# Four-layer transformer block on one core: first layer reordered at both ends, fold pieces placed early, first quantised chunk summed one step later

**Trace summary.** One profiled execution on the slowest core, in us unless ns is written; L12 is line 12 of the kernel. 1 busy time (PEld: TensorE's weight loads), 2 busy tenths in 40 slices (PEclk: granted clock), 3 DMA queues, 4 the chain that ended last, 5 costly groups with the idle time before them and its releaser, 6 DMA issues. The chain is left out here.

```text
span 1114.4 us, 16415 instructions
## 1 busy us (share of the span) xinstructions
PE 906.2 (81%) x5434; PEld 574.3 (52%) x5434; DVE 606.9 (54%) x1308; ACT 361.5 (32%) x790; POOL 374.6 (34%) x450
## 2 busy tenths in 40 slices
PE   4699887999997678987999897993999886999500
PEld 2555543565654565654477453442657654777300
DVE  3878512676679653463675301112577485777533
ACT  2345542323321343542333311220333234666200
POOL 1135561222223373230033233003023304777376
PEclk9899996999999798998999998996899998999855
DMA  8000005211000100006000776765300096776343
GB/s 289 1 1 1 1 1 188 75 36 40 1 1 0 66 1 1 1 25 230 1 1 1 325 277 238 288 217 180 100 1 1 21 427 260 200 205 202 118 123 113
DMA packets 40497, 118.59 MB, mean 106 GB/s; under 512 B 7648, under 2 KB 25888, under 8 KB 37856
## 3 DMA queue, kind: packets, MB, share of 16 engines
q1 hardware_dynamic: 29024, 76.90, 19.3%
q0 software_dynamic: 7104, 19.41, 6.5%
q10 hardware_dynamic: 4288, 21.25, 4.9%
HBM read 102.32 MB, written 15.20 MB: 105 GB/s over the span
## 5 line engine op out<-in xcount | busy, mean ns | idle before, releaser
L1906 POOL DMA_INDIRECT g_pairs<-xd,moe_tok x80 | 78.7, 983 | 63.2 <-DVE moe_tok L2277 39.1
L1559 PE MATMUL fold_q_ps<-L1q_XT,L1q_M 128*128 128x512 f32 x192 | 93.9, 618 | 1.0 <-PEq L187 1.0
L1669 DVE TENSOR_TENSOR g_pairs<-fold_q_ps,L1q_tab 128x512 f32<-128x512 f32 x96 | 59.5, 682 | 31.3 <-PE fold_q_ps L1559 31.3
L2043 PE MATMUL moe_ps<-f_wb,moe_hT 128*64 x256 | 63.8, 379 | 1.1 <-ACT moe_hT L2168 0.8
L294 PE MATMUL L_u_ps<-L_wffn,L_fT 128*128 128x512 f32 x128 | 61.1, 612 | 0.0
L1710 POOL TENSOR_TENSOR fold_step<-fold_minus_q,fold_sc 128x512 bf16<-128x512 bf16 x12 | 13.9, 1155 | 138.8 <-DVE fold_minus_q L1691 138.8
L1912 POOL DMA_INDIRECT L3w_xn<-ys,moe_slot x48 | 45.4, 947 | 31.3 <-DMA ys<-g_pairs 17.0
L1559 PEld LDWEIGHTS fold_q_ps<-L1q_XT,L1q_M 128*128 128x128 f32 x192 | 35.4, 195 | 34.2 <-issue 33.8
L988 POOL TENSOR_TENSOR lat_E<-lat_E,lat_total 128x1024 f32<-128x1024 f32 x14 | 26.7, 1908 | 74.1 <-DVE lat_total L1028 74.1
L2025 PE MATMUL moe_ps<-f_wa,moe_xT 128*64 x96 | 45.5, 618 | 0.3 <-DMA moe_wa_second<-in_L_wa 0.3
L2028 PE MATMUL moe_ps<-moe_wa_second,moe_xT 128*64 128x512 f32 x96 | 45.5, 619 | 0.0
(11 more groups left out here) (391 smaller groups left out, 2298.2 us busy)
## 6 DMA issues: line engine op xcount, KB each, us to landing
moe_wa_second<-in_L_wa SPq DMA_DIRECT2D x12, 1024.0 KB, 4.9
ys<-g_pairs SPq DMA_DIRECT2D x80, 128.0 KB
g_pairs<-in_L_wa SPq DMA_DIRECT2D x8, 768.0 KB, 8.2
lat_more<-in_L_wa SPq DMA_DIRECT2D x8, 768.0 KB, 6.7
L2w_XT<-in_L_wb SPq DMA_DIRECT2D x12, 512.0 KB, 5.6
f_wb<-in_L_wb ACTq DMA_DIRECT2D x1, 4096.0 KB, 36.5
fold_wa<-in_L_wa SPq DMA_DIRECT2D x3, 896.0 KB, 4.7
L_wffn<-in_L_w ACTq DMA_DIRECT2D x1, 2048.0 KB, 10.4
```

The lines of the kernel that those rows point to most:

```text
L1559: mm = nc.tensor.matmul(q_ps[:, n % 2, x, :], F.M[:, g % 2, ic, x, c * P:(c + 1) * P], XT[:, ic, half * BANK:(half + 1) * BANK], start=ic ...
L1669: return nc.vector.tensor_tensor(dst.rearrange("p (b t) -> p b t", b=2), q_ps[:, p, x, :].rearrange("p (b t) -> p b t", b=2), F.tab[:, c, ...
L1906: nc.gpsimd.indirect_dma_start(out=x[:, n % R, :], out_offset=None, in_=xd, in_offset=bass.IndirectOffsetOnAxis(ap=tok[:, n:n + 1], axis=0 ...
L2043: nc.tensor.matmul(y_ps[0:SUB, n % 2, 0:D], hT[:, n % 2, c, 0:SUB], wb[:, bass.ds(experts[n], 1), c, :].rearrange("p e o -> p (e o)"), sta ...
```

**Starting point.**

| | before |
|---|---|
| median of 3 runs | 1117.64 us |
| profiled execution, its own time | 1116.17 us |
| profiled execution, span | 1114.4 us |
| TensorE (PE) busy, share of the span | 906.2 us, 81% |
| VectorE (DVE) busy | 606.9 us, 54% |
| ScalarE (ACT) busy | 361.5 us, 32% |
| GpSimd (POOL) busy | 374.6 us, 34% |
| TensorE busy in 26 to 40 us / 40 to 80 us / 80 to 120 us | 9.75 / 33.47 / 36.67 us |
| VectorE busy in the same three stretches | 11.41 / 31.70 / 32.08 us |
| TensorE busy in 160 to 170, 170 to 180, 180 to 190 us | 6.85 / 7.50 / 5.37 us |
| TensorE busy in 220 to 340 us | 118.48 us |

**Reference program.**

```python
x = x + _L0_xattn_ref(_layernorm(x), ctx_512, Wq, Wkv_expand, Wout)      # 16 heads, causal, 64 keys per batch
x = x + _L0_ffn_ref(_layernorm(x), wg, W, b)                            # 8 experts, top 1
x = x + _L1_xattn_ref(_layernorm(x), ctx_512, Wq, w_kc_q, w_kc_kv, W_qr, W_kr, Wo)   # latent attention with rope
x = x + _L1_ffn_ref(_layernorm(x), w_gate_up, w_proj)                   # ternary-quantised weights
...                                                                     # layers 2 and 3, not touched by the change
def _L0_xattn_ref(q, latent_kv, Wq, Wkv_expand, Wout):
    qp = q @ Wq.T
    k, v = jnp.split(latent_kv @ Wkv_expand.T, 2, axis=-1)
    ...
    scores = jnp.where(causal, jnp.einsum('bhqd,bhkd->bhqk', qh, kh) * inv_sqrt_d, finfo.min)
    out = jnp.einsum('bhqk,bhkd->bhqd', softmax(scores), vh)
    ...
def _L0_ffn_ref(x, wg, W, b):
    probs = softmax(xt @ wg); idx = argmax(probs)
    expert_out = jnp.einsum('nh,eoh->neo', xt, W) + b[None]
    return einsum('ne,neo->no', one_hot(idx) * gate, expert_out)
def ternary_quant(w, g=64):
    scale = jnp.clip(jnp.mean(jnp.abs(w_g), axis=-1, keepdims=True), 1e-08, None)
    q = jnp.clip(jnp.round(w_g / scale), -1, 1)
    return q * scale
```

**Modification.** It touches layer 0 and the roped scores of layer 1; the arithmetic is the same apart from the order in which the terms of the last tile are added.

- Ahead of step 0: the loads of layer 0's own constants get semaphores of their own. The first tile is turned and projected between the keys and the values. Its scores come before the value matmuls. The keys of batch 0 alone are spread (VectorE, both halves) before the scores; the other batches and the values are spread by VectorE after the first shift. The rope of the context moves from VectorE to GpSimd, its three copies from VectorE to ScalarE.
- Pieces 0 to 7 move from steps 8 to 11 into steps 1 and 2, and use the experts' PSUM banks (`early`), which nothing else uses before step 3. Piece 8 stands at the end of step 10, pieces 9 and 10 at the end of step 11.
- The terms of the last tile are added by VectorE in seven additions of 128x256, each as soon as its experts' terms are kept, in place of GpSimd's additions.
- Layer 1: the sum of chunk 0 (and its quantisation) moves from step 0 to step 1. The other chunks stay in steps 2, 4, ..., 22.

```diff
+        early = u_ps[:].rearrange("p a e o -> p a (e o)")
+        FIRST_PIECES = {1: (0, 1, 2, 3), 2: (4, 5, 6, 7)}
+        LATE_PIECES = {10: (8,), 11: (9, 10)}
...
                 def score(t):
...
+                    if t == 0:
+                        pe.wait_ge(kbd0, 1)
+                    elif t == 2:
+                        pe.wait_ge(kbd0, 2)
+                        pe.wait_ge(kbd1, 1)
...
-                pe.wait_ge(ctx_loaded, 32)
-                pe.wait_ge(w_loaded, 64)
+                pe.wait_ge(ctx_loaded, 16)
+                pe.wait_ge(rope_loaded, 32)
                 for c in range(2):
                     mm = nc.tensor.transpose(u_ps[0:DC, 0, 0, c * P:(c + 1) * P], ctx2[:, c, :], G.ident[:])
                 mm.then_inc(ctx_turned, 1)
+                turn_x(0)
                 pe.wait_ge(ctx_kept, 1)
+                pe.wait_ge(w_loaded, 64)
...
                 mm.then_inc(kv_made, 1)
+                project(0)
+                pe.wait_ge(rows, 1)
+                for c in range(2):
+                    mm = nc.tensor.transpose(u_ps[:, 0, 1, c * P:(c + 1) * P], dup[:, c].rearrange("p a d -> p (a d)"), G.ident[:])
+                mm.then_inc(ctx_turned, 1)
+                score(0)
                 for b in range(NB):
...
-                pe.wait_ge(v_kept, 1)
-                turn_x(0)
-                project(0)
-                pe.wait_ge(kbd0, 1)
-                pe.wait_ge(kbd1, 1)
-                score(0)
                 for i in range(LAST):
...
-                    if i in (10, 11, 12):
-                        piece(2 * i - 16 + (i > 10))
-                    if i == 12:
-                        piece(10)
+                    for k in FIRST_PIECES.get(i, ())[:2]:
+                        piece(k, early)
...
-                    if i in (8, 9):
-                        piece(2 * i - 16)
...
-                    if i in (8, 9, 10):
-                        piece(2 * i - 15)
...
-                    if i in (10, 11):
-                        piece(6 if i == 10 else 8)
+                    for k in FIRST_PIECES.get(i, ())[2:]:
+                        piece(k, early)
...
+                    for k in LATE_PIECES.get(i, ()):
+                        piece(k, aux)
...
+                def add_terms(t):
+                    w, x = terms[:, t % 2], G.X[:, t, :]
...
+                    nc.vector.tensor_tensor(w[:, 6, :], w[:, 6, :], w[:, 7, :], ALU.add).then_inc(folded, 1)
+                    dve.wait_ge(folded, 6)
+                    nc.vector.tensor_tensor(x, x, w[:, 6, :], ALU.add).then_inc(summed, 1)
...
                     if live(i):
                         shift(i)
+                    if i == 0:
+                        keep_values()
+                        for b in range(1, NB):
+                            ins = spread_keys(0, b)
+                        ins.then_inc(kbd0, 1)
...
     GROUPS, STEPS, PIECES, CHUNKS = 4, 6, 11, 12
+    CHUNK_AT = {1: 0, **{2 * k: k for k in range(1, 12)}}
...
                         project(g, st, 0)
-                        if n % 2 == 0:
-                            total(n // 2)
+                        if n in CHUNK_AT:
+                            total(CHUNK_AT[n])
+                        summing = n // 2 + 1 if n else 0
```

More of the change, by code:

```diff
@@ L189, in _ @@
             def _(sp):
-                sp.dma_start(ctx2[:], a["ctx_512"].rearrange("(c p) d -> p c d", p=P)).then_inc(ctx_loaded, 16)
+                sp.dma_start(ctx2[:], a["ctx_512"].rearrange("(c p) d -> p c d", p=P)).then_inc(rope_loaded, 16)
+                sp.dma_start(rope[:], a["c_rope_k"].rearrange("c p d -> p c d")).then_inc(rope_loaded, 16)
                 sp.dma_start(G.ident[:], a["c_ident"]).then_inc(ctx_loaded, 16)
@@ L193, in _ @@
                 sp.dma_start(G.X[:, 0:2, :], x[:, 0:2, :]).then_inc(x0_loaded, 16)
-                sp.dma_start(rope[:], a["c_rope_k"].rearrange("c p d -> p c d")).then_inc(misc_loaded, 16)
-                sp.dma_start(causal[:], a["c_causal"]).then_inc(misc_loaded, 16)
+                sp.dma_start(causal[:], a["c_causal"]).then_inc(causal_loaded, 16)
                 sp.dma_start(G.X[:, 2:NT, :], x[:, 2:NT, :]).then_inc(x_loaded, 16)
+                sp.dma_start(F.wa, a["L1_wa"][0]).then_inc(l1_loaded, 16)
+                sp.dma_start(F.wkr[0:DC], a["L1_wb"][0, :, 0:2 * P]).then_inc(l1_loaded, 16)
+                sp.dma_start(F.wkr[DC:P, 0:P], a["L1_wb"][0, :, 2 * P:3 * P]).then_inc(l1_loaded, 16)
+                sp.dma_start(bias[:], a["L0_b"]).then_inc(misc_loaded, 16)
                 for dst, name in ((G.tri, "c_tri"), (G.iota, "c_iota"), (G.count32, "c_count")):
@@ L243, in turn_p @@
                     need(pe, b_kept, t - 2)
+                    if t == 0:
+                        pe.wait_ge(v_kept, 1)
                     for j in range(HP):
@@ L283, in rate @@
                         pe.wait_ge(q_kept, 3)
+                        pe.wait_ge(router_loaded, 16)
                     for c in range(KC):
@@ L290, in expert_pair @@
                     if n == 0:
-                        pe.wait_ge(ffn_loaded, 32)
+                        pe.wait_ge(ffn_loaded, 16)
+                        pe.wait_ge(piece_kept, 8)
                     need(pe, u_kept, n - 1)
@@ L317, in turn_next, with piece @@
                     mm.then_inc(n_turned, 1)
-                def piece(i):
+                def piece(i, into):
                     if i == 0:
-                        pe.wait_ge(l1_loaded, 64)
+                        pe.wait_ge(l1_loaded, 48)
+                        pe.wait_ge(ctx_kept, 2)
+                    elif i == 8:
                         pe.wait_ge(shifted, NT)
                     need(pe, piece_kept, i)
-                    fold_piece(nc, G, F, aux, i, F.wa, [F.wkr[0:DC, 0:P], F.wkr[0:DC, P:2 * P], F.wkr[DC:P, 0:P]]).then_inc(piece_made, 1)
-                pe.wait_ge(ctx_loaded, 32)
-                pe.wait_ge(w_loaded, 64)
+                    fold_piece(nc, G, F, into, i, F.wa, [F.wkr[0:DC, 0:P], F.wkr[0:DC, P:2 * P], F.wkr[DC:P, 0:P]]).then_inc(piece_made, 1)
+                pe.wait_ge(ctx_loaded, 16)
+                pe.wait_ge(rope_loaded, 32)
                 for c in range(2):
@@ L407, in turned, with keep_piece @@
                     return ps.rearrange("p (c x) -> p c x", c=KC)
-                def keep_piece(i):
+                def keep_piece(i, come):
                     act.wait_ge(piece_made, i + 1)
-                    keep_folded_piece(nc, F, aux, 0, i).then_inc(piece_kept, 1)
+                    keep_folded_piece(nc, F, come, 0, i).then_inc(piece_kept, 1)
                 def spread(t, i):
@@ L424, in _ @@
                 keep(G.ctxT[:], u_ps[0:DC, 0, 0, :], ctx_turned, 1, ctx_kept)
+                keep(xT[:, 0], turned(a_ps[:, 0:D]), x_turned, 1, x_kept)
+                keep(qT[:, 0], turned(b_ps[:, 0:D]), q_made, 1, q_kept)
                 act.wait_ge(w_loaded, 64)
@@ L427, in _ @@
                 for h in range(8):
-                    ins = nc.scalar.activation(kbd[:, 1, :, h, :], kvT[:, 1, :].rearrange("p (b l) -> p b l", b=NB), ACT.Copy, scale=mask[:, h:h + 1])
+                    ins = nc.scalar.activation(kbd[:, 1, 1:NB, h, :], kvT[:, 1, HL:].rearrange("p (b l) -> p b l", b=NB - 1), ACT.Copy, scale=mask[:, h:h + 1])
                 ins.then_inc(kbd1, 1)
-                keep(xT[:, 0], turned(a_ps[:, 0:D]), x_turned, 1, x_kept)
-                keep(qT[:, 0], turned(b_ps[:, 0:D]), q_made, 1, q_kept)
+                act.wait_ge(ctx_turned, 2)
+                nc.scalar.copy(G.kT[:], u_ps[:, 0, 1, :])
+                v = u_ps[:, 0, 1, :].rearrange("p (b l) -> p b l", b=NB)
+                act.wait_ge(cleared, 1)
+                nc.scalar.copy(G.kbd[0:DC, :, 0:HL], v[0:DC])
+                nc.scalar.copy(G.kbd[DC:P, :, HL:2 * HL], v[DC:P]).then_inc(ctx_kept, 1)
                 for i in range(LAST):
@@ L438, in _ @@
                         keep(xT[:, (i + 1) % 2], turned(a_ps[:, 0:D]), x_turned, i + 2, x_kept)
[L439 to L442, removed]
+                    for k in FIRST_PIECES.get(i, ())[:2]:
+                        keep_piece(k, early)
                     if live(i - 5):
@@ L471, in _ @@
                         spread(i - 3, 3)
-                    if i in (10, 11):
-                        keep_piece(6 if i == 10 else 8)
+                    for k in FIRST_PIECES.get(i, ())[2:]:
+                        keep_piece(k, early)
                     if live(i - 2):
@@ L476, in _ @@
                         keep(combT[:, i % 2, :], b_ps[:, P:2 * P], c_turned, i - 1, c_kept)
+                    for k in LATE_PIECES.get(i, ()):
+                        keep_piece(k, aux)
             @block.gpsimd
@@ L487, in _, with finish_rows @@
                 link = Chain(pool)
+                hd = DC // 2
+                cos = rope[:, 0:1, :].to_broadcast([P, 2, DC])
+                pool.wait_ge(rope_loaded, 32)
+                nc.gpsimd.tensor_copy(half[:, :, 0:hd], ctx2[:, :, hd:DC])
```

(84 more changed lines are left out.)

41 lines of the change are left out of this document (19 added, 22 removed).

**Outcome.** Faster: a run takes 0.7% less time than it did.

The changed kernel takes 1109.22 us (median of 8 runs, 1103.25 to 1115.98) against 1117.55 us (median of 8 runs, 1115.75 to 1123.48). The ratio is 0.993, 95% interval 0.9905 to 0.9955: 0.7% faster, 8.3 us, about half of the 16 us that were forecast.

A forecast was written before the change was run, and what follows sets the result against it. The prediction took the kernel, where the change acts, as bound by chains at both ends of layer 0 and by TensorE between. Start 4.5, steps 8 to 10 5, tail 4 and layer 1 2.5 sum to 16 us: 1102 us, range 1094 to 1110.

The forecast's parts named there:

- about 4 us less: End of layer 0, after the last expert matmul: piece 8 up first and sums on VectorE leave about 9.5 us, 4 less.
- another 2.5 us back: Start of layer 0: pieces 0 to 7 fill steps 1 and 2, whose scores have little slack, giving back 2.5 us.
- four pieces no longer stand between the expert matmuls, about 5 us: Layer 0, steps 8 to 10: four pieces leave the expert matmuls, saving 0.8 + 0.8 + 1.3 + 2.3, about 5 us.
- 2.5 us stay: Start of layer 1: of TensorE's 4.38 us idle for the first chunk, 2.5 us remain as gain after load and scale waits.

**Why the prediction was right on the side and off by half.**

The time fell as forecast, and 1109.22 us is just inside the range of 1094 to 1110. But 16 us were forecast and 8.3 measured, and the likeliest class, faster by over 1%, did not come: the kernel is 0.7% faster. That the number fell inside the range is in part luck: the same kernel gave 1110.37 us in a second set of ten runs, and three of the four steps of the sum failed while the fourth came out larger than forecast.

**The main cause of the gain** is the reordered start of layer 0. With all the pieces back in their old late places and the rest of the change kept, VectorE began its reduce over the scores of tile 3 7.2 us earlier than before the change, and layer 1 began 9.3 us earlier. In the changed kernel these leads were 1.5 and 8.0 us. So the early pieces took 5.7 us from the start and gave 5.4 back in the tail of layer 0 (from the end of the last expert matmul to the beginning of layer 1). Moving them gained nothing that the times show: 1108.34 us with the pieces late, 1110.37 for the whole change on the same chip, intervals overlapping. The sum by stages below books this trade as a small start and a large tail. No run put the start back alone.

**The tail: the step "about 4 us less" was undersized.** The tail fell from 13.6 to 7.2 us, 6.4 us. It takes both parts of the change: with the pieces back in their late places this stretch took 12.6 us, with the sum of the last tile back on GpSimd 9.9. I had read three pieces in series behind the last expert matmul of the kernel before. There are five, 2.3 us apart (3.1 for the last), and the change leaves three.

**The start: the step "another 2.5 us back" for the early pieces was mis-sized.** I had said: VectorE's first causal mask 10 us earlier, 3.3 us of spreading behind it, 2.5 us for the pieces, net 4.5 (these add up to 4.2). The mask came 11.6 us earlier, and 9.8 to 10.7 in three other executions with the same start; the spreading cost 3.2. The pieces cost 7.0, seen by running the changed kernel with the pieces late: from the first mask to the reduce of tile 3 it took 31.5 us instead of 38.5. I had counted their TensorE time against 1.5 to 2.7 us of slack and let the rest be absorbed. 4.8 us of the 7.0 came in every execution with early pieces: their matmuls and the waits for their copies, 0.57 us and more each, stand between the scores that VectorE wants. The other 2.1 us came with the lower clock. In the profiled changed kernel the granted clock was 0.79 in 30 to 40 us; in three other executions with the same pieces it was 0.96 to 1.00, and they took 36.3 to 36.4 us. TensorE had just waited 3.3 us for VectorE, and the first two groups of four piece matmuls took 1.49 and 1.65 us, not 0.81.

**Steps 8 to 10: the step "four pieces no longer stand between the expert matmuls, about 5 us" failed.** From the reduce of tile 3 to the last expert matmul the time was 107.3 us before and after, and 105.7 and 105.9 in two other executions without the pieces there; with the pieces back it was 106.2. Six pieces left these steps, the four that I had priced and two that had stood where TensorE waits for VectorE. Without those two the waits grew (from 1.72 to 2.37 us in one place, 1.90 to 2.55 in the next). The granted clock fell from 1.00 to 0.83 and from 0.83 to 0.66 in the windows of 120 to 130 and 140 to 150 us. Four expert matmuls behind the first wait took 3.23 us in place of 1.88; behind the second they had been slow before, 3.33 us, and took 3.62. With filler matmuls, whose results nothing reads, put into the same two places the clock stayed at 1.00, both groups took 1.88 us and the stretch took 102.6 us: 3.1 to 4.7 us less, nearly the 5 us that I had forecast for taking work out. The Trainium skill says in "TensorE: Matmul & The Clock Gate" (What's actually happening) that "the default state is throttled, and activity releases the throttle". This trace agrees: 1.88 us for four expert matmuls behind filler, 3.23 and 3.62 behind a wait.

**Layer 1: the step "2.5 us stay" had the wrong sign.** This was the later sum of the first quantised chunk. The wait of 4.4 us for that chunk went, but the scale of the second chunk waits until GpSimd has finished the first, 3.9 us on VectorE and 3.2 us on TensorE, and TensorE waited 3.3 us for the fold weights, which come 7 us after layer 1 begins. I had named both and priced them at about 2 us together, the 4.4 less the 2.5. From the first projection of layer 1 to the ropes of its fourth step the kernel before took 35.9 us; six executions with the chunk in the second step took 35.9 to 39.4 us, mean 37.1. The changed kernel with the chunk back in the first step took 34.8 there and 1106.05 us in all, against 1110.37 for the change on the same chip, intervals overlapping. The later chunk alone in the kernel before took 37.2 us there, and the time did not differ (1117.68 against 1119.01 us).

**The sum as measured:** 1.5 (start) + 0.05 (steps 3 to 10) + 6.4 (tail) - 3.4 (layer 1) = 4.6 us at the end of layer 1's ropes in one execution, 7.2 in another, where layer 1 lost 0.6.

**From there to 8.3 us** lies code that the change doesn't touch. In the second half of layer 1 the profiled execution of the kernel before had a lower clock than all the others. The windows view of the kernel before, 410 to 440 us:

```profile
410.00:440.00 30.00, 23.24 (x97) 15.60 (x96) 9.94 (x22) 10.66 (x20) 10.87 (x17) 0.83 0.00 0
```

and of the changed kernel:

```profile
410.00:440.00 30.00, 24.67 (x127) 16.18 (x128) 10.15 (x20) 10.97 (x21) 13.08 (x22) 0.95 0.00 1
```

Between the first and the last hidden product of that half (409.7 to 490.3 us before) the kernel before took 80.6 us, and both executions of the changed kernel and all five variants 77.5 to 77.6, among them the kernel before with nothing but the later chunk. Layers 2 and 3 gave some back: from the first norm of layer 2 to the end it took 616.3 us before, 623.8 and 627.4 in two executions of the changed kernel, and from 615.3 to 625.5 in the variants. I have one profile of the kernel before, so how far these parts are its habit and how far chance stays open. That the time behind the start of an untouched stage varies by 12 us was in none of my terms.

**What to carry to other kernels.**

Before taking work out of a busy engine's waits, look at what that work does there: on TensorE a small piece in a wait can be free and can keep the clock up. Taking six pieces out of three steps gained at most 1.6 us here where about 5 were forecast, and filler matmuls in two waits brought the rest. When work moves from one end of a stage to the other, add up what it costs in the new place before counting the gain in the old one: here 5.7 us against 5.4. Price work that moves into a new stretch at the clock of that stretch and with the copies that it must wait for, not at the durations of the old place. When a step of a ring is moved next to its neighbour, write down the full chain between the two (here mark, three GpSimd operations, scale) before counting the wait that it saves.

**What the runs showed of the hardware.**

- The time of one program goes nearly in the order of its mean granted clock. The eight runs of the changed kernel gave 0.906 and 1115.98 us, 0.907 and 1110.95, 0.909 and 1113.7, 0.911 and 1108.97, 0.911 and 1109.48, 0.912 and 1107.39, 0.915 and 1105.05, 0.918 and 1103.25. A spread of 12.7 us within one program is larger than its gain. Whether the clock or the order of waits behind it is first, the runs don't tell.
- The normalisation that the experts wait for (128x256, VectorE) took 1.34 us with GpSimd adding at the same time (124.36 us on VectorE, 124.29 us on GpSimd) and 0.41 us without. The Trainium skill says in "GPSIMD Engine Reference" (1. Specifications) that GpSimd shares its SBUF interfaces with VectorE, with contention for VectorE instructions in a 2-port mode or with two SBUF inputs. This trace agrees that they contend, by 0.9 us each time; which of the two conditions the normalisation meets no row here shows. The 0.9 us are part of the waits of 2.37 and 2.55 us behind which TensorE was slow, and they were there before the change too (1.35 and 1.34 us).
